# Convolution taps folded into the first quantised weights, and a last stage of three parts instead of two halves

**Profiler page.** How to read it: one execution, slowest core, us unless ns; L and a number is a source line. 1 busy time by engine, 2 the same in 40 slices (tenths; PEclk the granted TensorE clock), 3 DMA queues, 4 the chain that set the end, 5 groups by cost and what they waited for, 6 DMA issues and landing times.

```text
span 336.0 us, 8327 instructions
## 1 busy us (share of the span) xinstructions
PE 314.0 (93%) x3368; PEld 257.5 (77%) x3368; DVE 225.5 (67%) x419; ACT 217.1 (65%) x340; POOL 131.0 (39%) x137
## 2 busy tenths in 40 slices
PE   8797999999999999999999998889999988998894
PEld 8466878788788788787877777779999945677893
DVE  6688865867758757857759555448998635444964
ACT  2644767677577558666764657799999635354564
POOL 6798737328626245254220037036991200000100
PEclk9999999999999999999999999999999999999997
DMA  7199946958938948849669185685610000000001
GB/s 228 55 211 236 225 121 155 242 127 196 225 78 216 218 119 179 186 117 217 149 160 217 49 282 156 154 214 21 28 9 0 2 0 2 0 3 2 1 2 27
DMA packets 16394, 40.56 MB, mean 121 GB/s; under 512 B 5130, under 2 KB 9354, under 8 KB 16356
## 3 DMA queue, kind: packets, MB, share of 16 engines
q1 hardware_dynamic: 14740, 35.62, 46.5%
q0 software_dynamic: 1328, 4.00, 5.3%
q10 hardware_dynamic: 288, 0.41, 0.4%
HBM read 18.13 MB, written 0.23 MB: 55 GB/s over the span
## 4 chain that ended last, share of the span: by engine, by line
PE 70%; DVE 17%; ACT 6%; issue 3%; POOL 2%; DMA 1%; DVEq 0%; ACTq 0%; POOLq 0%
PE bank L434 12%; PE bank L511 10%; PE banks L487 9%; DVE rowmax L1231 8%; PE bank L421 5%; PE bank L410 5%; PE banks L770 2%; PE bank L729 2%; PE bank L728 2%; PE bank L730 2%; PE banks L714 2%; PE banks L715 2%; PE banks L716 2%; ACT probs L978 2%; PE bank L872 2%
## 5 line engine op out<-in xcount | busy, mean ns | idle before, releaser
L1231 DVE TENSOR_REDUCE rowmax<-bank 128x1 f32<-128x500 f32 x168 | 108.8, 676 | 26.0 <-PE bank L511 24.2
L978 ACT ACTIVATE probs<-banks 125x896 f32<-125x896 f32 x96 | 85.1, 917 | 34.7 <-PE bank L434 21.4
L511 PE MATMUL bank<-k_hi,qd_hi 128*128 128x500 f32 x168 | 69.7, 452 | 5.4 <-DVE rowmax L1231 2.3
L487 PE MATMUL banks<-q_st,k_st 97*125 97x224 f32 x384 | 59.3, 283 | 1.5 <-ACT probs L978 1.0
L487 PEld LDWEIGHTS banks<-q_st,k_st 97*125 97x125 f32 x384 | 52.5, 188 | 9.3 <-ACT probs L978 4.3
L511 PEld LDWEIGHTS bank<-k_hi,qd_hi 128*128 128x128 f32 x168 | 29.6, 189 | 18.6 <-DVE rowmax L1231 11.7
L434 PE MATMUL bank<-probs,v_aug 125*18 125x112 f32 x1536 | 41.5, 260 | 1.0 <-ACT probs L978 1.0
L434 PEld LDWEIGHTS bank<-probs,v_aug 125*18 125x18 f32 x1536 | 35.4, 98 | 8.7 <-ACT probs L978 5.8
L1530 POOL CAST k_hi<-k_f 128x500 fp32r<-128x500 f32 x21 | 12.6, 601 | 71.8 <-ACT k_f L910 66.7
L1592 POOL TENSOR_TENSOR w_lo<-w_sb,w_hi 128x512 fp32r<-128x512 f32 x16 | 23.7, 1491 | 28.5 <-DVE w_hi L1262 27.7
L1310 DVE TENSOR_TENSOR h_lo<-h_f,h_hi 128x448 fp32r<-128x448 f32 x32 | 30.6, 1001 | 2.3 <-ACT h_f L1031 2.0
(11 more groups left out here) (248 smaller groups left out, 536.6 us busy)
## 6 DMA issues: line engine op xcount, KB each, us to landing
k_st<-k_hi SPq DMA_DIRECT2D x64, 187.5 KB, 6.0
ctx_nat<-ctx_in SPq DMA_DIRECT2D x9, 672.0 KB
k_st<-k_lo SPq DMA_DIRECT2D x28, 187.5 KB, 6.5
ctx<-ctx_in SPq DMA_DIRECT2D x6, 672.0 KB
w_sb<-w_in POOLq DMA_DIRECT2D x4, 512.0 KB, 8.1
q_st<-qd_hi SPq DMA_DIRECT2D x64, 28.0 KB, 2.3
late<-late_in POOLq DMA_DIRECT2D x1, 861.5 KB, 9.6
q_st<-qd_lo SPq DMA_DIRECT2D x28, 28.0 KB, 3.0
```

Of the source, the lines that this page charges most:

```text
L487: last = mm(bank[2 * (t % 2) + g // 2][0:KT, GC * (g % 2):GC * (g % 2) + GC], k_st[par][0:97, g, KT * t:KT * t + KT], q_st[0:97, par, GC * ...
L511: mm(bank[row_bank(b, u)][:, 0:CH], qd_hi[:, o, 128 * c:128 * c + 128], k_hi[:, o, CH * m:CH * m + CH], start=True, stop=True).then_inc(se ...
L978: A(probs[0:KT, (NT * b + t) % RING, :].rearrange("p (a c) -> p a c", a=2), ps_all[0:KT, 2 * (t % 2):2 * (t % 2) + 2, 0:2 * GC], ACT.Exp). ...
L1231: V.tensor_reduce(rowmax[:, NCH * c + m:NCH * c + m + 1], bank[row_bank(b, u)][:, 0:CH], AX.X, ALU.max)\
```

**Old kernel.**

| | before |
|---|---|
| median of 3 runs | 337.86 us (337.5 to 339.36) |
| the profiled execution, its time | 337.87 us |
| the profiled execution, its span | 336.0 us |
| PE busy | 314.0 us (93%) |
| DVE busy | 225.5 us (67%) |
| ACT busy | 217.1 us (65%) |
| POOL busy | 131.0 us (39%) |

**Reference program.**

```python
h = bit_linear(x, w1)                 # 128 -> 512; x quantised per token, w1 to {-1, 0, 1} times one scale
h = depthwise_conv1d(h.transpose(0, 2, 1), conv_w, conv_b)   # three taps along the 56 tokens, padded by zeros
h = h.transpose(0, 2, 1)
h = jax.nn.silu(h)
return bit_linear(h, w2)              # 512 -> 128; h quantised per token
...
x = x + jnp.tanh(g_xattn[1]) * _L1_xattn_ref(ctx_1024, ctx_1024, _layernorm(x, axis=-1), ...)
x = x + jnp.tanh(g_ffn[1]) * _L1_ffn_ref(_layernorm(x, axis=-1), ...)
```

**Patch.** The three taps are multiplied into the ternary weights ahead of time: the taps are laid out along the free axis by 12 small DMAs, spread over the partitions by 8 more, and GpSimd makes three weight arrays `w1_taps`. The hidden values then come from three products for each chunk of 128, accumulated in PSUM over three shifted views of the zero-padded tokens, and SiLU reads PSUM, with the convolution's bias. The copy, the first tap and `convolution` go. The last stage goes by three parts, of tiles 0 and 1, of tile 2 and of tile 3; more of its first two parts is mixed into pairs 2 and 3 of the attention, an early small SiLU is put on ScalarE, the 54 products that keep the array busy become 6, and the store is in three pieces.

```diff
@@ buffers
-        hid = [hid0, o_all[:, :, :].rearrange("p b c -> p (b c)")]
+        hid1 = o_all[:, :, :].rearrange("p b c -> p (b c)")
-        hconv = w1_sb[:, 0:FC * NB * SP1].rearrange("p (c b s) -> p c b s", c=FC, b=NB)
+        TAPS = 3
+        x_pad = hid0[:, 0:NB * SP1].rearrange("p (b s) -> p b s", b=NB)
+        w1_taps = at("w1_taps", KST0, [128, TAPS, F])
+        tap_rows = o_all[:, :, :].rearrange("p b c -> p (b c)")[:, 0:TAPS * F].rearrange("p (t f) -> p t f", t=TAPS)
...
+        TURNS = rows_of(0) + rows_of(1) + [("C", 0, 0), ("C", 1, 0)] + rows_of(2) + rows_of(3) + [("C", 2, 0), ("C", 3, 0)]
...
-        HALF_BANKS = [(6, 7), (0, 1)]
+        PARTS = [range(0, 2), range(2, 3), range(3, 4)]
+        PART_BANKS = [(6, 7), (0, 1), (3, 4)]
+        HIDDEN_BANKS = [(6, 7, 5, 2), (0, 0, 1, 1), (3, 3, 4, 4)]
@@ sync
-            for hf in range(2):
-                half = slice(HT * hf, HT * hf + HT)
-                sp.wait_ge(sem("x4_done"), HT * (hf + 1))
-                sp.dma_start(out_v[:, half, :], x_tok[:, half, :]).then_inc(sem("stored"), 16)
-            sp.wait_ge(sem("stored"), 32)
+            sp.wait_ge(sem("att0_mm"), 2)
+            taps = la("convw").rearrange("p (c t) -> p c t", c=FC)
+            for t in range(TAPS):
+                for c in range(FC):
+                    sp.dma_start(tap_rows[0:1, t, 128 * c:128 * c + 128], taps[:, c, t]).then_inc(sem("taps_row"), 16)
+            sp.wait_ge(sem("taps_row"), 16 * TAPS * FC)
+            sp.dma_start(tap_rows[1:16, :, :].rearrange("p t f -> p (t f)"),
+                         tap_rows[0:1, :, :].rearrange("p t f -> p (t f)").unsqueeze(1).to_broadcast([1, 15, TAPS * F]))\
+                .then_inc(sem("taps_sixteen"), 16)
+            sp.wait_ge(sem("taps_sixteen"), 16)
+            for i in range(1, 8):
+                sp.dma_start(tap_rows[16 * i:16 * i + 16, :, :], tap_rows[0:16, :, :]).then_inc(sem("taps_spread"), 16)
+            for ks in PARTS:
+                at = slice(ks[0], ks[-1] + 1)
+                sp.wait_ge(sem("x4_done"), ks[-1] + 1)
+                sp.dma_start(out_v[:, at, :], x_tok[:, at, :]).then_inc(sem("stored"), 16)
+            sp.wait_ge(sem("stored"), 16 * len(PARTS))
@@ tensor
-            def hidden_products(hf):
+            def hidden_products(hf, cs):
+
                 pe.wait_ge(sem("xq_T"), hf + 1)
-                pe.wait_ge(sem("fw1_q"), 1)
-                for c in range(FC):
-                    last = mm(bank[HALF_BANKS[hf][c // 2]][:, HN * (c % 2):HN * (c % 2) + HN], la("fw1")[:, 128 * c:128 * c + 128],
-                              x_T[:, HN * hf:HN * hf + HN], start=True, stop=True)
-                    if c % 2:
-                        last.then_inc(sem("h1_mm"), 1)
+                pe.wait_ge(sem("x_edges"), 1)
+                pe.wait_ge(sem("w1_taps"), TAPS)
+                for c in cs:
+                    for t in range(TAPS):
+                        last = mm(hidden_at(hf, c), w1_taps[:, t, 128 * c:128 * c + 128],
+                                  x_pad[:, batches(hf), t:t + SQ], start=(t == 0), stop=(t == TAPS - 1))
+                    last.then_inc(sem("h1_mm"), 1)
 
...
+                if p == 2:
+                    transpose_c(1)
                 for j in range(NCH):
                     m = turn(("P", p, j))
                     for i in range(TPC):
                         t = TPC * j + i
                         last = tp(m[0:KT, 128 * i:128 * i + 128], p_row[p % 2][:, KT * t:KT * t + KT], ident)
                     last.then_inc(sem("pt_done"), 1)
+                    if (p, j) == (2, 0):
+                        output_projection(0)
+                if p == 1:
+                    transpose_c(0)
+                if p == 2:
+                    half_to_tokens(0)
                 if p >= 1:
-                    transpose_c(p - 1)
+                    pe.wait_ge(sem("c_nat"), p)
                 for t in range(NT):
                     if t % TPC == 0:
                         pe.wait_ge(sem("p_T"), NCH * p + t // TPC + 1)
                     for bb in range(2):
                         last = mm(out_bank(p)[64 * bb:64 * bb + 64, 0:D], p_T[0:KT, 128 * t + 64 * bb:128 * t + 64 * bb + 64],
                                   ctx_pair[p][0:KT, bb, D * t:D * t + D], start=(t == 0), stop=(t == NT - 1))
-                    if (p, t) == (2, 5):
-                        output_projection(0)
+                    if (p, t) == (3, 5):
+                        xq_transposes(0)
+                        transpose_c(2)
+                    if (p, t) == (3, 7):
+                        output_projection(1)
+                    if (p, t) == (3, 10):
+                        half_to_tokens(1)
                 last.then_inc(sem("pv1_done"), 1)
-                if p == 2:
-                    half_to_tokens(0)
-            xq_transposes(0)
             transpose_c(NB // 2 - 1)
-            output_projection(1)
-            hidden_products(0)
-            half_to_tokens(1)
-            keep_warm(30, bank[2])
+            output_projection(2)
+            hidden_products(0, range(1))
+            half_to_tokens(2)
+            hidden_products(0, range(1, FC))
+            xq_transposes(1)
             hidden_to_tokens(0)
-            xq_transposes(1)
-            hidden_products(1)
-            keep_warm(24, bank[2])
+            hidden_products(1, range(FC))
+            xq_transposes(2)
+            hidden_products(2, range(2))
             hidden_to_tokens(1)
+            hidden_products(2, range(2, FC))
             hq_transposes(0)
             output_products(0)
+            hidden_to_tokens(2)
             hq_transposes(1)
             output_products(1)
+            keep_warm(6, bank[2])
+            hq_transposes(2)
+            output_products(2)
@@ scalar
-                A(x_T[:, HN * hf:HN * hf + HN], bank[HALF_BANKS[hf][0]][:, 0:HN], ACT.Copy).then_inc(sem("xq_T"), 1)
-
-            def taps_and_silu(hf):
-                def silu(c):
-                    act.wait_ge(sem("conv_done"), FC * hf + c + 1)
-                    at = NTOK * c + HN * hf
-                    A(hid[1][:, at:at + HN], hid[0][:, at:at + HN], ACT.Silu).then_inc(sem("silu_done"), 1)
-
-                act.wait_ge(sem("conv_edges"), 1)
-                for i in range(FC // 2):
-                    act.wait_ge(sem("h1_mm"), FC // 2 * hf + i + 1)
-                    A(hconv[:, 2 * i:2 * i + 2, HB * hf:HB * hf + HB, 1:1 + SQ],
-                      bank[HALF_BANKS[hf][i]][:, 0:2 * HN].rearrange("p (c b s) -> p c b s", c=2, b=HB), ACT.Copy)\
-                        .then_inc(sem("h1_read"), 1)
+                act.wait_ge(sem("x_edges"), 1)
+                A(x_pad[:, batches(hf), 1:1 + SQ], bank[PART_BANKS[hf][0]][:, 0:width(hf)].rearrange("p (b s) -> p b s", b=2 * len(PARTS[hf])), ACT.Copy)\
+                    .then_inc(sem("xq_T"), 1)
+
+            def silus(hf):
                 for c in range(FC):
-
-                    act.wait_ge(sem("h1_read"), FC // 2 * hf + c // 2 + 1)
-                    A(hid[0][:, NTOK * c + HN * hf:NTOK * c + HN * hf + HN].rearrange("p (b s) -> p b s", b=HB),
-                      hconv[:, c, HB * hf:HB * hf + HB, 0:SQ], ACT.Identity,
-                      scale=la("convw")[:, 3 * c:3 * c + 1], bias=la("convb")[:, c:c + 1]).then_inc(sem("tap0"), 1)
-                    if c >= 1:
-                        silu(c - 1)
-                silu(FC - 1)
+                    act.wait_ge(sem("h1_mm"), chunks_ready(hf, c))
+                    at = NTOK * c + rows(hf).start
+                    A(hid1[:, at:at + width(hf)], hidden_at(hf, c), ACT.Silu, bias=la("convb")[:, c:c + 1])\
+                        .then_inc(sem("silu_done"), 1)
 
...
+                if p == 2:
+                    evac_c(1)
                 for j in range(NCH):
                     n = NCH * p + j
                     act.wait_ge(sem("pt_done"), n + 1)
...
                     A(p_T[0:KT, 512 * j:512 * j + 512], bank[turn_bank(("P", p, j))][0:KT, :], ACT.Copy).then_inc(sem("p_T"), 1)
                     if (p, j) == (0, 1):
                         pair_exp(1)
-                if p >= 1:
-                    evac_c(p - 1)
+                    if (p, j) == (2, 0):
+                        half_y(0)
+                if p == 1:
+                    evac_c(0)
                 if 1 < p + 1 < NB // 2:
                     pair_exp(p + 1)
-                if p == 2:
-                    half_y(0)
             evac_xq(0)
+            evac_c(2)
+            half_y(1)
+            A(tgate[:, 0:1], ea("bq"), ACT.Silu)
             evac_c(NB // 2 - 1)
-            half_y(1)
-            taps_and_silu(0)
+            half_y(2)
+            silus(0)
             evac_xq(1)
+            evac_xq(2)
+            silus(1)
             round_hidden(0)
-            taps_and_silu(1)
+            silus(2)
             evac_hq(0)
             round_hidden(1)
             evac_hq(1)
+            round_hidden(2)
```

(137 more changed lines are left out.)

10 lines of the change are left out of this document (5 added, 5 removed).

**Effect.** New time over old: 0.9864, so faster.

| | before | after |
|---|---|---|
| median in the same call | 338.5 us (337.5 to 339.36, 4 runs) | 333.81 us (332.88 to 334.73, 4 runs) |
| ratio after to before | | 0.9864, 95% interval 0.9835 to 0.9893 |
| the profiled execution's span | 336.0 us | 331.0 us |
| PE, DVE, ACT, POOL busy | 314.0, 225.5, 217.1, 131.0 us | 309.0, 220.7, 212.8, 134.5 us |

What follows compares the result with a forecast made beforehand. The passage from the last pair's result to the last addition was taken as the bound; copies, taps and additions removed, products added, a shorter one-tile tail put the last addition 3.9 us earlier, at 329.4 us: 334.0 us, range 331.0 to 336.4.

Steps and rivals of the forecast that it cites:

- What bounds the stage: From the last pair's result (306.6 us) to the last addition (333.3 us): 26.7 us, ScalarE and VectorE alternating, TensorE only warming.
- More TensorE work in place of warming work: Products with folded weights: twelve for part 0 take 4.6 us, 24 for parts 1 and 2 some 5.5 us, replacing warming products.
- The milestones: Path after pair 3, 0.8 us later: part 0's products end 313 us, the others 321, tile 3 transposed 324, last addition 329.4.
- the table load: SiLU's table load on ScalarE, in the chain after the last pair: the change takes its 1.28 us off the chain.
- one tile's last passage: Tail, from tile 3's first transpose to the last addition: estimated 5.4 us, where two tiles took 6.9 us.
- the rival that was named: Last stage: three parts hold each other up on in-order engines, three meeting points at 1.8 us each, 339.5 us; slower given 0.07.
- The store: End of the kernel, behind the last addition: 2.7 us of store.
- The folding on GpSimd: Making the folded weights on GpSimd: three times 1.56 us, while it is idle and nothing waits.

**Why the prediction was right, and which of its terms were not.**

The forecast was 334.0 us, 331.0 to 336.4, and faster; measured were 333.81 us beside 338.5 us before, a ratio of 0.9864 (0.9835 to 0.9893). In the profiled executions the last addition of the kernel before ended 27.1 us behind the start of the last pair's result, and that passage, as I call it, became 22.5 us. The main cause of the gain is the folding of the three convolution taps into the weights: with the folding, the early table and fewer warming products, but with two halves and the old order, the kernel already ran at a ratio of 0.9841 (0.9816 to 0.9866), 332.17 us. With the three parts and no folding it ran at 1.0097 (1.0067 to 1.0128). So the folding carries the gain, from 1 to 0.9841 with two halves and from 1.0097 to 0.9864 with three parts, and the split into three parts adds nothing to it that these runs can show. The fewer warming products weren't tried by themselves; none of them stood on the chain of waits of the kernel before.

**What bounds the stage.** It was said that the passage from the last pair's result to the last addition sets the end, and that in it ScalarE and VectorE pass the taps to each other while TensorE only keeps warm. That held: the chain from 308.0 to 320.8 us is now nearly all TensorE.

**More TensorE work in place of warming work.** The twelve products of 224 columns were put at 4.6 us and took 1.15 + 2.27 + 1.15 = 4.57 us. The 24 products of 112 columns were put at 5.5 us, from the warming products of 128 columns, and took 2.67 + 1.59 + 1.34 = 5.60 us. The second figure matters: at half the columns a product still costs 0.23 us and not half of 0.38 us, so the products of the last two tiles took 5.6 us in two narrow parts and 4.8 us in one half of 224 columns, the taps folded in both.

**The milestones.** Forecast and measured: the last pair's result 0.8 us later (0.2 us; from the transposes of the first pair it took 0.6 us longer, but these came 0.4 us earlier); the products of tiles 0 and 1 done at 313 us (312.7); those of tiles 2 and 3 at 321 us (320.8); tile 3's hidden values transposed by 324 us (323.4); the last addition over at 329.4 us (328.9). The passage was thus forecast at 22.4 us and took 22.5.

**Where the figure was lucky.** The forecast gain was 3.9 us; the span fell by 5.0 us and the median by 4.7 us. Of the 1.1 us of span beyond the forecast, 0.6 lie behind the last addition and 0.4 ahead of anything that the change touches. The measured 333.81 us is so near to 334.0 us by luck in part: the gain was 0.8 us larger than forecast, and the kernel before had a median of 338.5 us beside the kernel after, where the forecast started from an execution of 337.87 us.

**The step that failed: the table load.** It was forecast that taking SiLU's table load of 1.28 us off the chain is part of what the change removes; the sum that gave the time had no term of its own for it. With the load moved ahead and nothing else changed the kernel took 338.93 us beside 338.04 us, a ratio of 1.0011 (0.9987 to 1.0036). The load did stand on the chain, but while it ran VectorE was working off additions that it owed in any case; it had a single gap of 0.36 us there, and the passage became 0.5 us shorter, not 1.28. The Trainium skill, on the page ScalarE: Activation LUTs, section What ACT_TABLE_LOAD costs, gives 1283 ns for the load and some 1380 ns more for a drain. The trace agrees with the first, 1.28 us; of the second it shows nothing: the load began 0.02 us after the activation before it, and SiLU began 0.01 us after the load.

**The term that was a little off: one tile's last passage.** It was put at 5.4 us from its first transpose and took 328.94 - 322.80 = 6.1 us, since VectorE made the additions of tiles 0 and 1 before it took tile 3's maximum, which began 0.7 us after the transposes were through. Besides, six warming products that the change left in the tail ran until 326.95 us, 0.4 us past the clipping of tile 3's values. These waits are the rival that was named, parts that hold each other up on in-order engines, at a smaller price than its 1.8 us for each of three meeting points. The sum didn't show the miss: it added the 5.4 us to the time at which the transposes are over, 324 us, and from there it took 5.5 us. With tile 3 served first and those six products left out, its last passage took 5.4 us, and the time from the last product with the folded weights to the last addition fell from 8.1 to 6.1 us. That kernel took 333.18 us, a ratio of 0.9843 (0.9789 to 0.9898), which can't be told from the kernel after: in its profiled execution 1.6 us of the 2.0 were lost to a lower clock.

**What was not separated.** The forecast counted the shorter last passage of one tile as a gain of the change and never asked what two folded halves would do. They need 21.7 us for the passage, and three parts 22.5 us. Both reach the end of the last product with the folded weights at the same point of the passage, after 14.3 and 14.4 us: the narrow parts pay 0.8 us more for their products, but start sooner. Behind that product the two halves need 7.4 us and the three parts 8.1 us, since tile 3's transposes began only 2.0 us after it (0.9 us with two halves). The third part then saves 0.4 us from the last block's first transpose to the last addition (6.5 to 6.1 us) and 0.3 us of store (2.4 to 2.1 us). The times of the two can't be told apart (ratios 0.9841 and 0.9864, whose intervals overlap).

**What was left out.** The store was carried over at 2.7 us, and the end came 2.1 us behind the last addition. With the taps folded and a last store of two tiles the end came after 2.4 us, so about half of these 0.6 us goes with the narrower store; the other half came with the folding, and its cause stays open. The folding on GpSimd was put at three times 1.56 us, from a subtraction into another type; its three multiplications took 1.09 us each, at 281.5 to 284.7 us, with nothing waiting for them.

**What to carry to other kernels.**

Where a linear step by channel stands behind a product, fold its factors into the weights when TensorE is idle or only warming there: here three times as many products cost less than a chain of small operations that crosses between two engines. Before splitting the last block into smaller parts, read what an operation costs at the smaller width; here half the columns cost 0.23 of 0.38 us on TensorE and over three quarters of the time on ScalarE and VectorE. And a piece of the chain of waits is not its own price: look at what the engine behind it had to do meanwhile.

**What the runs showed of the hardware.**

The granted clock fell in one kernel and not in another with the same work behind it (0.50 of full speed is the level of 1.2 GHz, 1.00 that of 2.4 GHz). Two kernels had the taps folded, two halves and no warming products ahead of half 1's. With half 0 mixed into the pairs, these products took 6.50 us, at a granted clock of 0.60 and then 0.55 over their first 4 us; in the old order they took 4.82 us at 1.00. In the three stretches of 2 us ahead of them TensorE had been busy for 2.00, 1.46 and 1.11 us in both. The kernel after and its variant with tile 3 served first have the same instructions up to the first products with the folded weights, and in the three stretches of 2 us ahead of these TensorE was busy for 2.00, 1.73 and 0.77 us in both. The clock stayed at 1.00 in the first and was 0.50 and 0.66 over the next 4 us in the second. The longest time without a product in that last stretch was 1.1 us. The Trainium skill, on the page TensorE: Matmul & The Clock Gate, Part 1, section What's actually happening, says that the gate follows how busy the array has been recently. The traces agree in that both falls came behind a stretch with gaps; but with equal busy times in the 6 us ahead the clock fell once and once not, and what decided it isn't shown. What this does to a comparison: the two falls cost 1.7 and 1.6 us, so a difference of under 1.5 us between two profiled executions can be one fall of the clock.
